# Weighing gathered rows ahead of an item's activation copy, and the shared unit's second half in four parts

## The diff under test

On DVE the weighing of pack i+3 moves from the end of step i of the second mixture's loop to its start, ahead of the copy of item i's turned activation; the first mixture gets an empty function there. The multiplication of gate and up for the shared unit's second half moves behind the arithmetic that yields the row numbers. On PE the six gate and six up matmuls of that half become four groups of three, and its neighbour, the first half's down product, becomes two groups of two tiles; they stand at other places between the steps of the dispatch.

```diff
@@ -1267,7 +1267,7 @@
                 v.scalar_tensor_tensor(g.y_pack[:, bass.ds(at, D)], ps[:, 6 + n % 2, 0:D], g.in_item[:, i:i + 1],
                                        g.y_pack[:, bass.ds(at, D)], ALU.mult, ALU.add).then_inc(y_done, 1)
 
-            def items(g, ahead, beside):
+            def items(g, ahead, before, beside):
                 y_at = {}
 
                 def load_y_at(i):
@@ -1280,6 +1280,7 @@
                 ahead()
                 times_up_e(g.item0)
                 for i in range(g.ITEMS):
+                    before(i)
                     act_across(g.item0 + i)
                     if i + 1 < g.ITEMS:
                         times_up_e(g.item0 + i + 1)
@@ -1296,7 +1297,10 @@
                 if i == PACKS + 3 * NT:
                     choice_weights()
 
-            items(first_moe, lambda: v.wait_ge(offs_done, OFFS), weigh_beside)
+            def nothing(i):
+                pass
+
+            items(first_moe, lambda: v.wait_ge(offs_done, OFFS), nothing, weigh_beside)
 
 
             v.tensor_copy(iota_k1[:, :, :], iota_f[:, :].unsqueeze(2).to_broadcast([P, P + 1, K1])).then_inc(tables_ready, 1)
@@ -1489,8 +1493,8 @@
             table1(0)
             table1(1)
             item_values(second_moe)
+            table_rows1()
             times_up_shared1(1)
-            table_rows1()
             item_places(second_moe)
             for p in (0, 2, 1, 3):
                 add_shared(p, 1)
@@ -1499,11 +1503,11 @@
                 for c in range(3):
                     weigh_rows(c)
 
-            def weigh_beside1(i):
+            def weigh_next(i):
                 if i + 3 < PACKS1:
                     weigh_rows(i + 3)
 
-            items(second_moe, weigh_first, weigh_beside1)
+            items(second_moe, weigh_first, weigh_next, nothing)
             v.wait_ge(x_shared, 2 * NP)
             for p in range(NP):
                 add_rows(p)
@@ -1895,6 +1899,12 @@
                 ranks_of(second_moe, 1)
                 ranks_end(second_moe)
 
+            def part_of_unit(o, c):
+
+                w = slice(o + P * c, o + P * c + P)
+                return split_product(up_bank(0) if o else gate_bank(0), w_hi[:, 0, w], w_lo[:, 0, w],
+                                     hT_hi[:, c, half(1)], hT_lo[:, c, half(1)], c == 0, c == C - 1)
+
             def table_part1(n):
 
                 t0, t1 = TABLES1[n]
@@ -1915,11 +1925,16 @@
 
             pe.wait_ge(sil_done[2], 1)
             pe.wait_ge(act_done[2], 1)
-            gate_up(1, 1, 0, 0, 1, between=place_half)
-            down_shared(1, 0, range(TH))
+            part_of_unit(0, 0)
+            place_half()
+            part_of_unit(0, 1).then_inc(gate_done[2], 1)
+            part_of_unit(2 * P, 0)
+            down_shared(1, 0, [0, 1])
             items_begin(second_moe)
+            part_of_unit(2 * P, 1).then_inc(gu_done[2], 1)
             pe.wait_ge(slot_step, SLOTS + 1)
             table_part1(0)
+            down_shared(1, 0, [2, 3])
             table_part1(1)
             items_across(second_moe)
             down_shared(1, 1, range(TH))
```

## What the kernel has to compute

```python
def _L1_ffn_ref(hidden_states, router_w, gate_up_w, down_w, shared_gate_w, shared_up_w, shared_down_w):
    ...
    B, S, D, I, E, K = (4, 128, 256, 128, 8, 2)
    x = hidden_states.reshape(-1, Dd)
    ...
    shared = jax.nn.silu(x @ shared_gate_w) * (x @ shared_up_w) @ shared_down_w
    logits = x @ router_w
    top_val, top_idx = jax.lax.top_k(logits, K)
    probs = jnp.zeros_like(logits).at[jnp.arange(T)[:, None], top_idx].set(jax.nn.sigmoid(top_val))
    xin = probs.T[:, :, None] * x[None]
    gu = jnp.einsum('etd,edf->etf', xin, gate_up_w)
    gate, up = jnp.split(gu, 2, axis=-1)
    h = jax.nn.silu(gate) * up
    expert_out = jnp.einsum('eti,eid->etd', h, down_w)
    combined = shared + expert_out.sum(axis=0)
...
x = x + _L1_ffn_ref(_layernorm(x, axis=-1), L1_ffn_router_w, ...)
```

## Where the time went without the edit

| what | value |
|---|---|
| time, median of 3 runs | 391.16 us (389.42 to 391.35) |
| profiled execution, its time | 393.71 us |
| profiled execution, its span | 392.0 us |
| granted PE clock, mean | 0.924 |
| PE busy | 319.3 us, 81% |
| DVE busy | 249.1 us, 64% |
| POOL busy | 170.8 us, 44% |
| ACT busy | 166.8 us, 43% |
| chain that ended last | PE 55%, DVE 17%, POOL 8%, issue 7%, DMA 7%, ACT 5% |

### Profiler output for the unedited kernel

One profiled execution on the slowest core, in us unless ns is written; L12 is line 12 of the kernel. 1 busy time (PEld: TensorE's weight loads), 2 busy tenths in 40 slices (PEclk: granted clock), 3 DMA queues, 4 the chain that ended last, 5 costly groups with the idle time before them and its releaser, 6 DMA issues.

```text
span 392.0 us, 6253 instructions
## 1 busy us (share of the span) xinstructions
PE 319.3 (81%) x1582; PEld 252.5 (64%) x1582; DVE 249.1 (64%) x804; ACT 166.8 (43%) x426; POOL 170.8 (44%) x205
## 2 busy tenths in 40 slices
PE   6898987899999999997999991786987777667920
PEld 5687766777787888876877770564875544445810
DVE  4999773887455565553777864586784933344625
ACT  3636554541256666654433338024573033333300
POOL 4346661200776565477766473031220174123540
PEclk9999998997899999999999997798998758999975
DMA  8996010399674222132322185959520032001237
GB/s 239 410 424 258 1 56 0 99 366 283 192 221 148 85 79 82 50 105 97 108 96 83 67 276 182 420 194 338 187 100 9 0 108 80 29 27 40 80 124 267
DMA packets 24465, 58.90 MB, mean 150 GB/s; under 512 B 3056, under 2 KB 16496, under 8 KB 23152
## 3 DMA queue, kind: packets, MB, share of 16 engines
q1 hardware_dynamic: 18288, 41.72, 30.1%
q0 software_dynamic: 6144, 16.79, 12.8%
HBM read 38.58 MB, written 11.53 MB: 128 GB/s over the span
## 4 chain that ended last, share of the span: by engine, by line
PE 55%; DVE 17%; POOL 8%; issue 7%; DMA 7%; ACT 5%; DVEq 1%; ACTq 0%; POOLq 0%; SPq 0%
PE ps L1769 20%; PE ps L1784 9%; PE ps L1760 4%; POOL ye_dram L620 4%; DMA y_in<-ye_dram 3%; PE ps L1777 3%; PE ps L1515 2%; PE ps L1517 2%; PE ps L1516 2%; PE ps L1830 2%; PE ps L1735 2%; POOL act_lo L591 2%; PE ps L1847 2%; PE ps L1630 1%; DVE stats L916 1%
## 5 line engine op out<-in xcount | busy, mean ns | idle before, releaser
L1769 PE MATMUL ps<-wx,xs 128*128 x408 | 108.8, 390 | 2.9 <-ACT xs L801 1.5
L613 POOL DMA_INDIRECT xg<-hn_dram,row_from x64 | 61.2, 956 | 78.0 <-DVE row_from L1134 25.9
L620 POOL DMA_INDIRECT ye_dram<-y_pack,row_to x64 | 62.6, 978 | 52.1 <-DVE y_pack L1267 41.0
L1769 PEld LDWEIGHTS ps<-wx,xs 128*128 128x128 f32 x408 | 73.8, 194 | 13.0 <-issue 5.4
L1246 DVE COPY actT_e<-ps 128x128 f32<-128x128 f32 x102 | 29.6, 290 | 61.4 <-PE ps L1777 60.8
L1784 PE MATMUL ps<-wx,actT_e 128*128 x204 | 62.4, 389 | 0.0
L1267 DVE SCALAR_TENSOR_TENSOR y_pack<-ps,in_item,y_pack 128x256 f32 x102 | 49.3, 483 | 13.3 <-issue 6.1
L793 ACT ACTIVATE xgT<-ps 128x256 f32<-128x256 f32 x64 | 24.6, 384 | 65.5 <-PE ps L1760 64.6
L801 ACT ACTIVATE xs<-xgT 128x256 f32 x102 | 42.2, 414 | 13.6 <-PE ps L1769 3.6
L809 ACT ACTIVATE sil_e<-ps 128x128 f32<-128x128 f32 x102 | 28.2, 276 | 38.6 <-PE ps L1769 38.5
L1760 PE MATMUL ps<-ident,xg 128*128 128x128 f32 x128 | 26.5, 291 | 17.7 <-DVE xg L1458 14.5
(11 more groups left out here) (223 smaller groups left out, 545.0 us busy)
## 6 DMA issues: line engine op xcount, KB each, us to landing
wx<-wx_dram SPq DMA_DIRECT2D x10, 1536.0 KB, 12.8
y_in<-ye_dram SPq DMA_DIRECT2D x4, 1536.0 KB, 11.4
y_pack<-zeros SPq DMA_DIRECT2D x1, 3584.0 KB, 15.7
hn_dram<-hn SPq DMA_DIRECT2D x4, 512.0 KB, 2.6
y_pack<-zeros SPq DMA_DIRECT2D x1, 2048.0 KB, 13.0
y_in<-ye_dram SPq DMA_DIRECT2D x4, 512.0 KB, 5.6
y_pack<-zeros SPq DMA_DIRECT2D x1, 1536.0 KB, 7.9
w_raw<-w_dram SPq DMA_DIRECT2D x3, 384.0 KB, 7.8
```

Source lines behind the costliest of these rows:

```text
L613: pool.indirect_dma_start(out=xg[:, n % NG, :], out_offset=None, in_=hn_dram, in_offset=bass.IndirectOffsetOnAxis(ap=g.row_from[:, c:c + 1 ...
L620: pool.indirect_dma_start(out=g.rows, out_offset=bass.IndirectOffsetOnAxis(ap=g.row_to[:, c:c + 1], axis=0), in_=g.y_pack[:, D * c:D * c + ...
L1769: mm = pe.matmul(ps[:, 2 + n % 2, 0:2 * P], xs[:, n % 2, P * c:P * c + P], g.wx[:, bass.ds(at + 2 * P * c, 2 * P)], start=(c == 0), stop=( ...
```

## Measured

New time over old: 0.9545, so faster.

The changed kernel takes 373.98 us (median, 372.36 to 374.48) against 391.25 us for the kernel before, measured beside it (389.42 to 394.18). The ratio is 0.9545, with a 95% interval of 0.9479 to 0.961: 17.3 us less.

The account below looks back on a forecast made before the run. The second item loop was taken as bound by a chain once around PE and DVE per pack, no engine full. Loop -12.9, start -2 and dispatch -0.8 us sum to -15.7 us: 375.5 us, range 372.5 to 380.5.

Parts of the forecast that it names:

- The loop: Second mixture's item loop: 1.75 us a pack in place of 2.92, 12.9 us less over 11 packs.
- The start of the loop: Stretch before the steady loop: PE's 1.9 us idle goes, a sooner clock may add some; 2 us less.
- The dispatch: Dispatch before the second loop: sooner count and product off the chain, up to 2.3 us; later shared-unit additions leave 0.8 us.
- The rival, a TensorE that stays at the lower clock: Second loop: PE stays at the low clock, 3.2 us an item, about 394 us in all; slower given 0.03.
- The tail: Scatters of the second loop's results, about 1.28 us each, keep pace with the items; no time counted.

## Afterwards

### Why the prediction was right, and where a term was too small

**The main cause.** In the second mixture's item loop VectorE multiplies each pack of 128 gathered rows by its probabilities (the weighing), and TensorE then turns the pack, that is, transposes it. Before the change the two in-order engines formed a ring. VectorE weighed a pack as the last operation of its step, behind a copy that waited for TensorE, and TensorE could not turn the pack, nor start anything behind it, until it was weighed: 32.17 us for 11 packs, 2.92 us each, with a wait of mostly 0.94 us at each turn. With the weighing ahead of the copy, and nothing else changed, the loop took 18.22 us for 11 packs and the kernel 374.97 us in place of 392.33. With everything changed but the weighing's place, a pack took 2.93 us and the kernel 390.3 us, though the clock was at its upper level. And with the weighing behind the result at the end of the step, but one pack further ahead, a pack took 1.67 us and the kernel 373.5 us. That last kernel has the same order of VectorE's operations as the changed one from pack 4 on, so it confirms the time but is no separate test. What counted is that a weighing stands one step sooner in VectorE's queue.

Stages of the profiled executions in us, from the shared unit's first product on:

| stage | before | changed | only the weighing moved | all but the weighing's move | weighing at the step's end, four packs ahead |
|---|---|---|---|---|---|
| to the first turn | 17.52 | 16.49 | 17.53 | 16.48 | 16.48 |
| to the turn of pack 4 | 11.56 | 6.97 | 8.18 | 9.77 | 6.95 |
| to the turn of pack 15 | 32.17 | 18.41 | 18.22 | 32.21 | 18.40 |

The changed kernel's three differences are -1.03, -4.59 and -13.76 us, -19.4 us in all, where the medians differ by 17.3 us (15.3 to 20.4 by the interval of the ratio). The weighing's move alone gives -17.3 us by its stages and -17.4 us by its medians.

**The loop: right.** The forecast took an item's time from the first mixture's loop, the same work without weighing (1.61 us), and added some for register loads: 1.75 us a pack and 12.9 us less. It is 1.67 us and 13.8 us less. Between the turns of packs 4 and 15 TensorE's idle time fell from 11.4 us to 0.1, and its busy time from 20.8 us to 18.3. VectorE had the room that the forecast gave it, and TensorE is the limit, busy for 12.87 of 13 us.

**The start of the loop: the term that was mis-sized.** The forecast gave 2 us for the packs before the steady loop: 1.9 us of TensorE's idle time, and next to nothing for a clock that rises sooner. From the first turn to that of pack 4 it was 4.6 us. With only the weighing moved it was 3.4 us: TensorE's idle time in that stage fell by 1.90 us (2.49 to 0.59), as forecast, and its busy time for the same matmuls by 1.48 us (9.07 to 7.59), where the granted clock between 322 and 327 us went from 0.61 to 0.98. With everything changed the idle time fell by 1.84 us and the busy time by 2.75 us (to 6.32), with the clock up already between 319 and 322 us (0.97). With everything changed but the weighing's move the stage gained 1.8 us: 2.35 us of busy time, with the clock at 0.93 between 319 and 322 us in place of 0.50, less 0.56 us of added waits. So a wait in this loop, which starts at the lower clock, was paid for twice: as the wait, and as matmuls that went on at half the clock, 2.07 us for the four of an item's gate and up against 1.03. These stages are from one execution of each kernel; how much the moment of the clock's rise varies between executions was not tried. The Trainium skill, in "TensorE: Matmul & The Clock Gate", Part 1, section "What's actually happening", says that the throttled clock is the default and that activity lifts it; the trace agrees, as with only the weighing moved TensorE was busy for all 8 us from 319 to 327 us, and the clock went from 0.50 (319 to 322 us) to 0.98 (322 to 327 us).

**The dispatch: about the right size, by half of the reasons.** The forecast saw two gains of up to 2.3 us together, the choice counted sooner and a product of 0.67 us taken off the chain. It cut them to 0.8 us because the shared unit's additions, which have to end before the first weighing, would begin later. Counted from the shared unit's first product, the first turn came 1.03 us sooner. The count did come 1.38 us sooner and the row numbers 1.64 us, and the additions held the rest back. But they began 1.02 us sooner (13.70 us in place of 14.72) and not later. And the product's place gave nothing: with it put back ahead of the row numbers, and all else as in the changed kernel, the row numbers came 0.37 us later and the first turn 0.24 us sooner. VectorE does the product ahead of the additions in either place, and at the old one it fills a wait of 0.25 us for TensorE.

**The rival, a TensorE that stays at the lower clock: it did not come about.** The clock was at 0.50 between 316 and 319 us and back at the upper level by 322 us.

**The tail: right.** The last scatter started 1.9 us behind the start of the last result, before (375.06 and 376.97 us) and after (355.65 and 357.57 us); scatters kept pace with the faster items.

**How the profile was read.** The Trainium skill, in "Perfetto Trace Analysis", section "Optimization Strategy", advises to look for the gaps of the engine that should be busy within one regime, and to ask which semaphore ends them. The forecast rests on such a reading: the averages over the span, 81% for TensorE and 64% for VectorE, show no loop with 0.94 us of wait in every 2.80. The same section says that a gap which repeats can mean too few buffers for the next tile. Here it meant something else: with only the weighing moved, and the same eight gather buffers, the gap was gone.

### What to carry to other kernels

Where two in-order engines feed each other in a loop, walk the ring once: an operation that needs nothing from this step, but stands behind one that waits for the other engine, puts its own time and the hand-over into every round. Put it one step sooner in its engine's queue. To place it ahead of the waiting operation, or to run it one iteration further ahead, came to the same order here, and took 1.25 us from each pack for an operation of 0.35 us. The same loop elsewhere in the kernel, without that operation, gave the new time beforehand (1.61 us there, 1.67 us here). An operation taken off one chain stays in its engine's queue: ask what it now delays, and whether it had filled a wait.

### What the runs showed of the hardware beyond that

The clock ahead of the loop and at its start differed with the work that stood there. With the shared unit's second half in parts, the stretch from 309 to 314 us ran at 1.00 with TensorE busy for only 1.96 us of 5, and its eight down matmuls took 1.96 us; with only the weighing moved, and that half in one piece, it ran at 0.50 with TensorE busy for 4.76 us, and the same eight took 3.75 us. Yet the upper clock did not last into the loop: behind a pause of 1.90 us ahead of the first turn it was at 0.50 between 316 and 319 us, in the changed kernel too. What set the level in each of these stretches was not tried by itself.
